# Expert weights gathered straight from fp32, three of eight pieces staged a block ahead, and attention maxima taken in two parts

**Trace summary.** The page is one execution under the profiler, slowest core; times in us unless marked ns, Lnnn a source line. Parts: engine busy times, 40 slices in busy tenths (PEclk is TensorE's granted clock), DMA queues, the critical chain, the costliest instruction groups (busy, mean ns, idle before and its releaser), DMA issues.

```text
span 2218.9 us, 33342 instructions; the slowest of 8 cores (2175.8 to 2218.9 us)
## 1 busy us (share of the span) xinstructions
PE 1700.4 (77%) x11026; PEld 1057.6 (48%) x11184; DVE 1057.6 (48%) x1959; ACT 697.2 (31%) x1392; POOL 461.5 (21%) x438
## 2 busy tenths in 40 slices
PE   0677747878887888653695596999999999999940
PEld 0233213333333333233463464777777777777720
DVE  6455635655665465352241242444444445444447
ACT  0144434444544554521120121222222222222236
POOL 2000000002000100104141232334333433433315
PEclk9899978889998988876797798999999999999975
DMA  9999999957995899677799798964494227220044
GB/s 176 148 115 123 146 195 134 142 87 94 130 135 82 106 128 135 202 193 156 103 214 179 102 285 134 288 200 105 122 349 100 41 45 233 62 49 11 2 161 189
DMA packets 93651, 310.67 MB, mean 140 GB/s; under 512 B 29136, under 2 KB 36528, under 8 KB 84656
## 3 DMA queue, kind: packets, MB, share of 16 engines
q0 software_dynamic: 73824, 231.29, 60.7%
q1 hardware_dynamic: 19664, 77.25, 11.8%
HBM read 566.50 MB, written 155.45 MB: 325 GB/s over the span
## 4 chain that ended last, share of the span: by engine, by line
PE 62%; DVE 10%; issue 6%; another core or an unknown queue 6%; DMA 6%; DVEq 5%; ACT 3%; ACTq 1%; POOL 1%; POOLq 0%; SPq 0%
PE psT L1296 14%; PE psO L1296 13%; PE psP L1309 6%; PE psS L1309 6%; DMA wsl<-wbf,widx 3%; PE psP L1120 3%; DVE mxv L651 3%; PE psS L1198 3%; PE psT L1219 3%; PE psO L1238 2%; PE psP L1132 2%; PE psS L1199 2%; PE psS L1201 2%; PE psP L1170 2%
## 5 line engine op out<-in xcount | busy, mean ns | idle before, releaser
L1296 PE MATMUL psT<-xfm,wsl 128*128 128x256 bf16 x2944 | 360.5, 277 | 105.0 <-DMA wsl<-wbf,widx 100.4
L894 DVE TENSOR_SCALAR tl<-psO,b1all 128x256 f32<-128x256 f32 x368 | 161.2, 479 | 521.9 <-PE psO L1296 443.9
L1041 ACT ACTIVATE su<-psT,b1all 128x256 f32<-128x256 f32 x368 | 154.2, 470 | 775.4 <-PE psT L1296 734.9
L1296 PEld LDWEIGHTS psT<-xfm,wsl 128*128 128x128 bf16 x2944 | 290.2, 99 | 178.4 <-issue 109.5
L651 DVE TENSOR_REDUCE mxv<-psS 128x1 f32<-128x768 f32 (+7 forms) x256 | 228.2, 892 | 299.6 <-PE psS L1201 289.3
L1296 PE MATMUL psO<-xfm,wsl 128*128 128x256 bf16 x2944 | 355.3, 274 | 0.0
L1010 ACT ACTIVATE attnT<-psT 128x512 bf16<-128x512 f32 x448 | 220.7, 506 | 372.4 <-PE psT L1219 153.6
L570 POOL DMA_INDIRECT wsl<-wbf,widx x176 | 176.9, 1005 | 635.0 <-PE psP L1309 567.1
L1296 PEld LDWEIGHTS psO<-xfm,wsl 128*128 128x128 bf16 x2944 | 290.3, 99 | 35.9
L511 POOL DMA_INDIRECT ids<-ent,posx x32 | 31.3, 979 | 954.8 <-DVE posx L802 946.3
L1309 PE MATMUL psP<-wsl,hb 128*128 128x512 bf16 x735 | 218.7, 379 | 0.1
(11 more groups left out here) (193 smaller groups left out, 1825.9 us busy)
## 6 DMA issues: line engine op xcount, KB each, us to landing
wbf<-wpk POOLq DMA_DIRECT2D x32, 3072.0 KB, 129.3
wsl<-wbf SPq DMA_DIRECT2D x8, 1536.0 KB, 11.2
xln<-x SPq DMA_DIRECT2D x16, 512.0 KB, 13.4
acc<-kaug SPq DMA_DIRECT2D x16, 512.0 KB, 33.7
xre<-x SPq DMA_DIRECT2D x16, 512.0 KB, 15.0
x<-xre SPq DMA_DIRECT2D x16, 512.0 KB, 14.2
x1b<-x SPq DMA_DIRECT2D x16, 512.0 KB, 7.1
zt<-acc SPq DMA_DIRECT2D x16, 512.0 KB, 12.2
```

The costliest lines, as they stand in the source:

```text
L894: e.tensor_scalar(l[:, hc * B:(hc + 1) * B], psL[sl][:, hc * B:(hc + 1) * B], b1all[:, c:c + 1], LIMIT, OP.add, OP.min)
L1041: a = e.activation(su[n % 2][:, hc * B:(hc + 1) * B], psG[sl][:, hc * B:(hc + 1) * B], AF.Silu, bias=b1all[:, c:c + 1], scale=ALPHA)
L1296: mm = e.matmul(ps[sl][:, hc * B:(hc + 1) * B], wsl[j][:, off + kc * 256 + hc * 128:off + kc * 256 + (hc + 1) * 128], xfm[b % 2][:, kc * B ...
```

**Timings so far.**

- time, median of 3 runs: 2232.2 us (2231.92 to 2265.56)
- profiled execution: 2220.45 us, span of its slowest core 2218.9 us
- cores' spans: 2175.8 to 2218.9 us
- busy: TensorE / VectorE / ScalarE / GpSimd: 1700.4 / 1057.6 / 697.2 / 461.5 us
- casting and gathering queue (q0): 231.29 MB, 60.7% of 16 engines' span
- memory read, written: 566.50 MB, 155.45 MB
- casts, 32 of 3072 KB: 129.3 us median from issue to landing

**Computes.**

```python
# layer 1: chunked causal attention; 16 heads of 64; a chunk of 512 queries
# sees its own chunk and the one before it
a = layernorm(x)
q, k, v = split(a @ w_qkv)
scores = q @ [k_prev, k].T / 8        # masked to causal, first chunk has no previous
out = softmax(scores) @ [v_prev, v] @ w_out
x = x + layernorm(out)
# layer 2: 8 experts, 2 per token
t = layernorm(x)
t' = t * rsqrt(mean(t*t) + 1e-5) * norm_scale
top_v, top_i = top_k(t' @ gate_w + gate_b, 2); w = softmax(top_v)
for each expert e:
    h = t' @ w1[e] + b1[e]                     # [*, 4096]
    g, l = min(h[::2], 7), clip(h[1::2], -7, 7)
    y += w[:, e] * ((g * sigmoid(1.702 g) * (l + 1)) @ w2[e] + b2[e])
x = x + layernorm(t + y)
```

**Modification.**

- The bf16 copy of the weights in memory, and the 32 casts into it, are gone. Each piece is gathered from the fp32 weights, and the DMA casts it on its way into its slot.
- Room is found for three more pieces (`stg`). Pieces 0 to 2 of the block after next are gathered into it; VectorE copies them to their slots in six halves during a block, in every block, whether the expert changes or not. Pieces 3 to 7 are gathered into their slots when these come free.
- The first block's pieces are loaded at the end of attention, three when the last projections are done and five after the last output product.
- The row maxima of the scores are taken in two parts, previous chunk and own chunk, each with its own wait, and joined per group.
- The projection weights come in smaller first parts. The helper rows of the score operands are cut from 64 to 2 (66 partitions in place of 128); the zeros for the lists and the sums are stored from another tile, spread over the first groups.
- The normalization of the attention output is folded in one operation.

```diff
@@ schedule
             for i in range(8):
-                add(g + 0.02 + 0.08 * i, "q", g, i)
+                for part in ((0, 1) if g >= KC else (1,)):
+                    add(g + 0.02 + 0.08 * i + 0.04 * part, "q", g, i, part)
@@
-    add(10, "zero")
+    for i in range(9):
+        add(i + 0.9, "zero", i)
...
-    add(t, "w0", 0)
...
-    add(t + 6.0, "w0", 1)
@@ pool_main
-        for q in range(QT):
-            if q == 12:
-                pool_scatter(e, 0)
-            if q == 18:
-                pool_scatter(e, 1)
-            if q == 23:
-                pool_scatter(e, 2)
-            pool_cast(e, q)
+        e.drain()
+        e.memset(kaug[64:66, :], 1.0).then_inc(aug_ok, 1)
+        pool_scatter(e, 0)
+        pool_scatter(e, 1)
+
+        e.wait_ge(kp_mm, C * KC)
+        e.wait_ge(v_mm, 2 * NT)
+        e.wait_ge(t1_ok, NT)
+        for j in range(NS):
+            pool_static(e, wsl[j], j, wf_in[0])
+        for j in range(NS):
+            pool_static(e, stg[j], NP + j, sf_in)
+        pool_scatter(e, 2)
+        e.wait_ge(o_mm, 2 * NT)
+        e.wait_ge(av_mm, KCUM[C * KC])
+        for j in range(NS, NP):
+            pool_static(e, wsl[j], j, wf_in[1])
         pool_scatter(e, 3)
         pool_moe(e)
@@
+    def pool_static(e, t, piece, done):
+        e.dma_start(out=t[:, :], in_=wpk_d[piece * 128:(piece + 1) * 128, :], max_dma_last_dim=8192).then_inc(done, 16)
@@
+    def pool_w(e, b, j, t, done, w_last):
+
+        e.indirect_dma_start(
+            out=t[:, :], out_offset=None, in_=wpk_d[:, :],
+            in_offset=bass.IndirectOffsetOnAxis(ap=widx[:, b * NP + j:b * NP + j + 1], axis=0),
+            bounds_check=w_last, oob_is_err=False).then_inc(done, 16)
+
+    def pool_stage(e, b, j, w_last):
+        if b < NB:
+            e.wait_ge(cp_ok, NS * (b - 2) + j + 1)
+            pool_w(e, b, j, stg[j], s_in[j], w_last)
+
+    def pool_slot(e, b, j, w_last):
+        if b < NB:
+            e.wait_ge(y2_mm, (b - 1) * NP + j + 1)
+            pool_w(e, b, j, wsl[j], w_in[j], w_last)
@@ pool_moe
+            if b + 1 < NB:
+                pool_bias1(e, b + 1)
+                pool_x(e, b + 1)
+            if b + 2 < NB:
+                pool_ids(e, b + 2)
+            if b >= 1:
+                pool_acc(e, b - 1, s_last)
+            pool_stage(e, b + 2, 0, w_last)
+            pool_slot(e, b + 1, 3, w_last)
+            pool_slot(e, b + 1, 4, w_last)
+            pool_stage(e, b + 2, 1, w_last)
+            pool_slot(e, b + 1, 5, w_last)
+            pool_slot(e, b + 1, 6, w_last)
+            pool_stage(e, b + 2, 2, w_last)
+            pool_slot(e, b + 1, 7, w_last)
@@ dve_main
-        e.memset(qaug[64:128, :], 0.0)
-        e.memset(kaug[64:128, :], 0.0)
+        e.memset(tmpa[0][:, :], 0.0)
@@
-                e.tensor_reduce(mxv[:, 8 * (g % 2) + n:8 * (g % 2) + n + 1], psS[:, klo:512 + 128 * (n % 4 + 1)],
-                                AX.X, OP.max).then_inc(mx_ok, 1)
+                r = slice(0, 512) if part == 0 else slice(512, 512 + 128 * (n % 4 + 1))
+                e.wait_ge(sc_mm, nu + 1)
+                m = 16 * (g % 2) + 8 * part + n
+                e.tensor_reduce(mxv[:, m:m + 1], psS[:, r], AX.X, OP.max).then_inc(mx_ok, 1)
@@ dve_moe
+    def dve_stage(e, b, half):
+
+        j, h = half // 2, slice(half % 2 * (WR // 2), (half % 2 + 1) * (WR // 2))
+        if half % 2 == 0:
+            e.wait_ge(y2_mm, (b - 1) * NP + j + 1)
+            e.wait_ge(s_in[j], 16 * b)
+        a = e.tensor_copy(wsl[j][:, h], stg[j][:, h])
+        if half % 2 == 1:
+            a.then_inc(cp_ok, 1)
...
+                if j >= 2 and b + 1 < NB:
+                    dve_stage(e, b + 1, j - 2)
@@ pe_main
-                    e.wait_ge(mx_ok, 8 * g + n)
-                if g >= KC:
-                    e.matmul(psS[:, 0:512], q, kaug[0:64, h0:h0 + W], start=True, stop=True)
...
+                    e.wait_ge(mx_ok, MCUM[g] + (2 * n - 1 + part if g >= KC else n))
+                if part == 0:
+                    e.matmul(psS[:, 0:512], q, kaug[0:64, h0:h0 + W], start=True, stop=True).then_inc(sc_mm, 1)
@@ pe_up
-            e.wait_ge(wf_in[j // 6], 96 if j < 6 else 32)
+            e.wait_ge(wf_in[0 if j < NS else 1], 16 * NS if j < NS else 16 * (NP - NS))
+        elif j < NS:
+            e.wait_ge(cp_ok, NS * (b - 1) + j + 1)
```

More of the change, by code:

```diff
@@ L26 @@
 SB_END = 229344
[L27 to L30, removed]
+NS = 3
 EPS, ALPHA, LIMIT, NEG = 1e-5, 1.702, 7.0, -1.0e30
@@ L43 @@
     KCUM.append(KCUM[-1] + units(_g))
+MCUM = [0]
+for _g in range(C * KC):
+    MCUM.append(MCUM[-1] + units(_g))
 def key_tile(g, n):
@@ L249, in build_nc @@
     lmv = sb("lmv", [128, 8], F32)
-    mxv = sb("mxv", [128, 16], F32)
+    mxv = sb("mxv", [128, 32], F32)
     hl = sb("hl", [128, 16], BF16)
@@ L255, in build_nc @@
     xss = sb("xss", [128, NT], F32)
+    onm = sb("onm", [128, NT], F32)
     lg = sb("lg", [128, 4 * E], F32)
@@ L298, in build_nc @@
     assert zb + 102400 + NB * 128 + 1024 <= SB_END
[L300 to L310, removed]
+    wsl = [at(f"wsl{j}", [128, WR], BF16, za + (j if j < NS else j + NS) * 2 * WR) for j in range(NP)]
+    stg = [at(f"stg{j}", [128, WR], BF16, za + (j + NS) * 2 * WR) for j in range(NS)]
+    zw = za + (NP + NS) * 2 * WR
+    ysb = [at(f"ysb{i}", [128, 2 * D], F32, zw + i * 8192) for i in range(2)]
+    xtm = [at(f"xtm{i}", [128, 2 * D], BF16, zw + 16384 + i * 4096) for i in range(2)]
+    xfm = [at(f"xfm{i}", [128, KC * B], BF16, zw + 24576 + i * 4096) for i in range(2)]
+    hb = at("hb", [128, HC * B], BF16, zw + 32768)
+    su = [at(f"su{i}", [128, 2 * B], F32, zw + 40960 + i * 2048) for i in range(2)]
+    tl = [at(f"tl{i}", [128, 2 * B], F32, zw + 45056 + i * 2048) for i in range(2)]
+    b2bc = at("b2bc", [128, D], F32, zw + 49152)
+    b1all = at("b1all", [128, NB * 2 * HC], F32, zw + 53248)
+    assert zw + 57344 + 8192 <= zb + 102400
+    r = zw
     sm = {}
@@ L313, in build_nc @@
                  ("bc8", NB * E), ("ebf", NB), ("oeb", NB * E), ("obb", NB * E), ("bb", NB), ("ib", NB),
-                 ("kk", NB), ("skp", NB), ("sb", NB), ("wr", NB), ("wif", NB * NP), ("b2f", NB), ("b1f", NB), ("va", NT)):
+                 ("kk", NB), ("skp", NB), ("sks", NB), ("wr", NB), ("wrs", NB), ("wif", NB * NP), ("b2f", NB), ("b1f", NB), ("va", NT)):
         sm[n] = at(n, [128, w], F32, r)
         r += -(-4 * w // 32) * 32
-    assert r <= zb + 49152
+    assert r <= zw + 16384
     NX = 11
[L320 to L327, removed]
+    x1b = [at(f"x1b{i}", [128, D], F32, za + NS * 2 * WR + i * 4096 if i < 9 else
+              zw + 57344 + (i - 9) * 4096 if i < NX else za + (i - NX) * 4096) for i in range(NT)]
+    xin = [at(f"xin{i}", [128, D], F32, za + 20480 + i * 4096) for i in range(2)]
+    zt = [at(f"zt{i}", [128, D], F32, za + 2 * NS * 2 * WR + i * 4096 if i < 15 else za + 28672) for i in range(NT)]
+    fst, fmv = at("fst", [128, NT * 12], F32, zw + 40960), at("fmv", [128, NT * 2], F32, zw + 41728)
+    frr, fmr = at("frr", [128, NT], F32, zw + 41856), at("fmr", [128, NT], F32, zw + 41920)
     psS = es.enter_context(nc.psum_tensor("psS", [128, 1024], F32))
@@ L338, in build_nc @@
     par_in, xl_in, xr_in = sem("par_in"), [sem("xl0_in"), sem("xl1_in")], [sem("xr0_in"), sem("xr1_in")]
-    wv_in, wqk_in, wo_in = [sem("wv0_in"), sem("wv1_in")], [sem("wqk0_in"), sem("wqk1_in")], sem("wo_in")
-    iota_ok, const_ok = sem("iota_ok"), sem("const_ok")
-    idz_st, x1_st, wbf_st = sem("idz_st"), [sem("x10_st"), sem("x11_st")], [sem(f"wbf{i}_st") for i in range(E)]
+    wv_in, wqk_in, wo_in = [sem("wv0_in"), sem("wv1_in")], [sem("wqk0_in"), sem("wqk1_in"), sem("wqk2_in")], sem("wo_in")
+    iota_ok, const_ok, aug_ok = sem("iota_ok"), sem("const_ok"), sem("aug_ok")
+    idz_st, x1_st = sem("idz_st"), [sem("x10_st"), sem("x11_st")]
     t2_st, id_st, id_in = [sem("t20_st"), sem("t21_st")], [sem(f"id{i}_st") for i in range(C)], [sem("id0_in"), sem("id1_in")]
@@ L353, in build_nc @@
     b1_in, b2_in, b1a_ok = sem("b1_in"), sem("b2_in"), sem("b1a_ok")
-    wf_in, w_in = [sem("wf0_in"), sem("wf1_in")], [sem(f"w{j}_in") for j in range(NP)]
+    wf_in, sf_in = [sem("wf0_in"), sem("wf1_in")], sem("sf_in")
+    w_in, s_in, cp_ok = [sem(f"w{j}_in") for j in range(NP)], [sem(f"s{j}_in") for j in range(NS)], sem("cp_ok")
     xtm_in = [sem("xtm0_in"), sem("xtm1_in")]
@@ L380, in sp_main @@
                             in_=x_d[tt * 128:(tt + 1) * 128, :]).then_inc(xl_in[j % 2], 16)
-                if tt == 1:
+                if tt == 4:
                     sp_params(e)
@@ L385, in sp_main @@
                 e.wait_ge(hlc_ok, g + 1)
-                if g == 0:
-                    e.wait_ge(idz_st, 32)
                 if g >= NQ:
@@ L407, in sp_main @@
             elif what == "zero":
-                for tt in range(NT):
-                    e.dma_start(out=acc_d[tt * 128:(tt + 1) * 128, :].rearrange("(p r) d -> p (r d)", p=32),
```

(125 more changed lines are left out.)

3 lines of the change are left out of this document (removed).

**Predicted.** Attention was taken to be bound by the DMA engines (0.93 busy), the experts by TensorE. 2232 less 120 (attention) and 65 (experts) gives about 2045 us, 8 in 10 between 1965 and 2135.

**After the run.** Run time went down by 1.2%.

The changed kernel takes 2217.6 us (median of 20 runs) against 2236.0 us of the kernel before (20 runs). The ratio is 0.9875, with an interval of 0.9838 to 0.9912: faster by 28 us, where 190 were forecast, and within the 2% that had been given a chance of 0.07. In the profiled execution of the changed kernel the granted clock was 0.81 for some 160 us of the experts' part on four cores (2 and 3 from 1231 us, 4 and 5 from 1928 us). By estimate (0.19 of 160 us, on four of eight cores) its experts' times are 10 to 15 us too long in the mean, and core 4 is read here outside of that stretch.

What follows compares the result with a forecast made beforehand.

Steps and rivals of the forecast that it cites:

- The sign: Whole kernel: faster by over 2% was given 0.88, within 2% 0.07, slower 0.05.
- Maxima in two parts: Attention: one part is read while the other is computed; 55 us back, less about 10 for 192 more VectorE starts.
- The clock: Attention: fewer gaps should lift TensorE's granted clock from 0.84, worth another 30 us.
- The wait for the shift row's DMA: Attention: without casts in the queue, TensorE's DMA wait (31.1 us) goes, worth 30 us.
- The start: Start of the kernel: less memset and no cast traffic give 15 us.
- The experts: Second half: the 100.4 us wait for gathered weights goes, 35 us of stalls allowed over seven switches; sum 65 us.
- The hand-over: Between attention's groups and the experts' first up product; the prediction gave it no term.
- The way to the other side: In the experts, casting gathers at some 100 GB/s and slow copies lose 150 us more, ending near 2240 us; within 2%: 0.07.

**Why the prediction was wrong.**

The sign was right and the size was not: 190 us were forecast and 28 came. The change removed what it was meant to remove (the start got 30 us shorter, the waits for the experts' weights, 100 us on one core, fell to 3), and three of its parts took most of that back: the maxima in two parts, the score product over 66 partitions in place of 128, and token rows gathered behind the experts' weights. With all three undone, the kernel runs at 0.947 of the time before in place of 0.9875: they cost 90 us of the 162 that are missing. That is the main cause of the outcome, and each was priced alone.

- **Maxima in two parts: 45 us forecast as a gain, a loss measured.** The step that failed is that a wait taken from TensorE is time won, with the matmuls taking as long as before. In the kernel before, the two parts alone cut the waits for the maxima from 77.5 to 51.8 us and made the kernel 17 us slower (1.0078); the changed kernel with the maxima in one part again is 38 us faster (0.9704 against 0.9875). The score products read 64 partitions and their neighbours 128, and at each switch the next weights are loaded only when the running product is through: 0.31 us from start to start in place of 0.22. Two parts double the switches, 384 more of them, worth 35 us at full clock; the busy time of TensorE in the 32 groups of attention grew by 50. The price that the prediction did name, 192 more starts of VectorE at 10 us, was not the one that counted. The Trainium skill says in "TensorE: Matmul & The Clock Gate", Step-by-step, that weight loads are pulled ahead of running matmuls when the row groups don't conflict or the load goes to the background weights; the trace agrees for equal partitions and for 66 beside 128 (0.22 us) and shows a loss where 64 and 128 meet (0.31 and 0.32 us).
- **The clock: 30 us forecast as a gain, a fall measured.** The reason given was that fewer gaps lift the granted clock. The clock between 350 and 700 us fell from 0.884 to 0.805 (means of eight cores). It moves between 0.5 and 1.0 there, that is 1.2 and 2.4 GHz. Nearly all of the fall comes from a part of the change that the prediction did not price at all, the cut of the second score product from 128 to 66 partitions. It leaves the pace at full clock alone (0.22 us from start to start), but in the kernel before, alone, it brings the clock to 0.819 and costs 27 us (1.0123); with the 128 partitions back in the changed kernel the clock is 0.877 and the kernel 31 us faster. The step fails without that cut too: with the 128 partitions and the one-part maxima back, TensorE's gaps in the groups are 146 us in place of 174, and the clock over the groups is 0.858 in place of 0.878. The Trainium skill says in "TensorE: Matmul & The Clock Gate", What's actually happening, that the clock is set by how busy TensorE has been. TensorE's busy time from 350 to 700 us did rise, from 292 to 313 us, but that settles nothing, since a lower clock makes the same products last longer; the two runs that change only how many partitions this product reads show that these count as well.
- **The wait for the shift row's DMA, 30 us: gone, worth little.** With the 128 partitions and the one-part maxima back, attention differs from before by the absent casts, the stores of zeros and a folded operation. Its groups take 785 us and not 798. Thirteen us net is all that came of it, that wait included (on core 4 it was 10 us then, 31 before): the gaps fell by 28 us, and TensorE's busy time rose by 15, from 624 to 639 us, at the lower clock just named.
- **The start: 15 us forecast, 30 measured.** Right in sign and too small in size. No casts, less memset and smaller first parts of the weights came together there, and no run takes them apart.
- **The experts: 65 us forecast, 33 measured in the profiled run, and 45 in a run with the same experts' code and the one-part maxima.** The weights of the next expert fitted about as reckoned: five pieces, 53 us of traffic, had a window of 59 us, with 35 us allowed for stalls. The waits for weights were 2 to 3 us on the cores that had any, and up to 33 us on a core once the waits for tokens no longer covered them. What the sum lacked is that the token rows use the same queue and were issued behind the weights: 10 to 66 us of waits on a core. Issued a block earlier, the kernel is 30 us faster (0.974), and the experts take 1005 us, 78 less than before, so the forecast of 65 was about the worth of the change without that loss. VectorE's copies, 0.95 us each, cost nothing that shows: on core 0, without waits, the 23 blocks took 978 us, and 994 were reckoned at the old pace; the down products' waits for VectorE (`hb`) were 11 us on cores 5 and 7, and 12 to 13 before.
- **The hand-over: nothing forecast, 16 us lost.** The first block waits 46 us for its tokens in place of 32 (core 4). Their gather needs the token lists, whose stores stand in the queue behind the loads of five pieces: issued from 973 us on, they land at 1005 us with the last piece, and GpSimd waits 24 us for them in place of 6. That the time comes back with another order was not tried.

The way to the other side that was named, slow gathers and slow copies, did not occur; the time came near its 2240 us by other causes. And with all three losses undone the kernel would be at about 2117 us (0.947 of 2236), still 72 us above the 2045 forecast: the waits for the maxima stay without the two parts (58 us on core 4), and the clock from 350 to 700 us stays at 0.866, no higher than the 0.884 before.

**What to carry to other kernels.**

Before a matmul's operand is cut in partitions, or a group of matmuls split, list how many partitions the neighbouring products read: each switch between 64 and 128 costs on both sides (0.09 us here), and a product that reads fewer partitions can cost clock although it does the same columns in the same time. A wait that disappears is a gain only if the busy time of the engine that waited does not grow; compare both, and the number of instructions, in one window. Where weights and activations are gathered through one queue, the small transfer that is needed first has to be issued first: here the order of the token rows was worth 30 us, about as much as the experts gained in the changed kernel (33).

**What the runs showed of the hardware.**

- Products of 512 columns at full clock start 0.22 us apart with equal partitions (64 after 64, 128 after 128, and 66 beside 128 too), and 0.31 to 0.32 us apart where 64 meets 128 or is followed by 66. At 1.2 GHz it is 0.40 to 0.43 us, and 0.54 to 0.57 with such a switch. In the records this looks like busy time, since a product is listed with 0.38 us in any case.
- Zero rows are not idle rows for the clock: 62 partitions of zeros in one product of many moved the mean granted clock from 0.819 to 0.884 in one kernel and from 0.805 to 0.877 in the other.
- Taking casts between two places in memory off the DMA engines (0.93 of their time in attention, 0.10 without) shortened the groups of attention by 13 us net in 798, with the granted clock over the groups at 0.858 and not 0.878.
- Stores issued 20 us behind five loads of 3 MB on the same queue landed with the last of these, 25 to 32 us after their issue (2 to 7 us in the kernel before).
